# Norm scales of seven images in the convolution's last step, the eighth's inside the attention, and the attention's buffers cleared by GpSimd

### What is the reference?

```python
def _ln_t(v, eps=1e-05):
    m = jnp.mean(v, axis=-1, keepdims=True)
    s = jnp.var(v, axis=-1, keepdims=True)
    return (v - m) / jnp.sqrt(s + eps)
...
x = x + _L0_conv_ref(_gn(x), L0_conv_W1, ...)
t = _to_tokens(x)
t = t + _L1_attn_ref(_ln_t(t), L1_attn_norm1_g, L1_attn_norm1_b, ...)   # layer_norm again inside, then heads, then MLP
t = t + _L1_ffn_ref(_ln_t(t), L1_ffn_router_w, L1_ffn_w1, ...)
x = _from_tokens(t, x)
```

### Which lines change?

- `norm_scales` and its block are gone. Its arithmetic is split into `variances`, `deviations` and `both_scales`, with two operations fewer for VectorE (the factors 0.5 and 1/128 are folded into others).
- For images 0 to 6 (56 tiles) `variances` stands in the convolution's last step before the last addition to `tok`, and `both_scales` after the last statistics.
- For image 7 (8 tiles) both stand on VectorE in the attention, after `norm(0, 0)` and `norm(0, 1)`; ScalarE's two roots stand after `h_out(1)` of step -1. GpSimd waits for these scales before the residual of image 7.
- GpSimd clears the attention's buffers at the start of its attention program in VectorE's place.
- ScalarE's load of the table for Exp moves from the start of its attention program to behind the two roots.

```diff
@@ -178,6 +178,44 @@
         raw3 = w2T[:, 0:EXPERTS * HIDP]
         r_mean, r_half, r_var = [sb(n, [P, TILES]) for n in ("rmean", "rhalf", "rvar")]
         r_guess = sb("rguess", [P, TILES], mybir.dt.int32)
+        scale_link, var_made, rooted = sem("scale_link"), sem("var_made"), sem("rooted")
+        FIRST_TILES, LAST_TILES = slice(0, (BATCH - 1) * BT), slice((BATCH - 1) * BT, TILES)
+        linked = [0]
+        LAST_SCALED = 2 * 7
+
+        def scale_chain(dve, ins):
+
+            ins.then_inc(scale_link, 1)
+            linked[0] += 1
+            dve.wait_ge(scale_link, linked[0])
+
+        def variances(dve, t):
+
+            dve.drain()
+            dve.tensor_tensor(r_mean[:, t], bst[:, t, 1], bst[:, t, 4], ALU.add)
+            dve.tensor_tensor(r_var[:, t], bst[:, t, 2], bst[:, t, 5], ALU.add)
+            scale_chain(dve, dve.tensor_tensor(r_half[:, t], bst[:, t, 1], bst[:, t, 4], ALU.subtract))
+            scale_chain(dve, dve.scalar_tensor_tensor(r_half[:, t], r_half[:, t], 0.25, r_half[:, t], ALU.mult, ALU.mult))
+            dve.scalar_tensor_tensor(r_var[:, t], r_var[:, t], 1.0 / P, r_half[:, t], ALU.mult, ALU.add).then_inc(var_made, 1)
+
+        def deviations(act, t, k):
+
+            for half in range(2):
+                act.wait_ge(var_made, 2 * k + half + 1)
+                act.activation(r_half[:, t], r_var[:, t], ACT.Sqrt, bias=eps5[:, 0:1]).then_inc(rooted, 1)
+
+        def both_scales(dve, t, k):
+
+            dve.wait_ge(rooted, 2 * k + 1)
+            scale_chain(dve, dve.reciprocal(sc_a[:, t], r_half[:, t]))
+            dve.scalar_tensor_tensor(sc_b[:, t], r_mean[:, t], -0.5, sc_a[:, t], ALU.mult, ALU.mult)
+            scale_chain(dve, dve.tensor_tensor(r_var[:, t], r_var[:, t], sc_a[:, t], ALU.mult))
+            dve.tensor_tensor(r_var[:, t], r_var[:, t], sc_a[:, t], ALU.mult).then_inc(var_made, 1)
+            dve.wait_ge(rooted, 2 * k + 2)
+            scale_chain(dve, dve.reciprocal(sc_c[:, t], r_half[:, t]))
+            scale_chain(dve, dve.tensor_tensor(sc_c[:, t], sc_c[:, t], sc_a[:, t], ALU.mult))
+            scale_chain(dve, dve.scalar_tensor_tensor(sc_d[:, t], r_mean[:, t], -0.5, sc_c[:, t], ALU.mult, ALU.mult))
+
         early = ctx.enter_context(ExitStack())
         w_redT = sb("w_redT", [P, 3 * RED], scope=early)
         w_taps = sb("w_taps", [P, TAPS * P], F32R, scope=early)
@@ in the convolution: ScalarE's step, then VectorE's
                             if g == 3 and has(-1):
                                 keep_conv(n - 1, 1)
+                            if g == 4 and isinstance(n, int) and n == BATCH:
+                                deviations(act, FIRST_TILES, 0)
...
+                            if g == T0_AT[1] - 1 and isinstance(n, int) and n == BATCH:
+                                variances(dve, FIRST_TILES)
                             if g == T0_AT[1] and has(-1):
                                 t0(n - 1, 1)
...
                     images(dve, step)
+                    both_scales(dve, FIRST_TILES, 0)
                     dve.drain()
-        def norm_scales(first, tag):
...
-                        for n, part in enumerate(fold):
-                            part().then_inc(folded, 1)
-                            dve.wait_ge(folded, n + 1)
-                        dve.wait_ge(rooted, 1)
-                        dve.reciprocal(sc_a[:, :], sd[:, :]).then_inc(step, 1)
...
-        norm_scales(True, "_1")
@@ attention, ScalarE
             def act_program(act):
-                act.preload_act_table(ACT.Exp)
                 act.wait_ge(S["bordered"], 1)
...
                         h_out(0)
                         h_out(1)
+                        if n == -1:
+                            deviations(act, LAST_TILES, 1)
+                            act.preload_act_table(ACT.Exp)
@@ attention, GpSimd
             def pool_program(pool, between):
+                pool.memset(hcm[:, 0:WIN], 0.0)
+                pool.memset(hcm[:, WIN + PIX:], 0.0)
+                for s in range(2):
+                    pool.memset(qcm[s][:, 0:WIN], 0.0)
+                    pool.memset(qcm[s][:, WIN + PIX:], 0.0)
+                pool.memset(qmax[:, :, :, :], 0.0)
+                pool.memset(q0[:, :], 0.0)
+                pool.memset(ptb[:, :, :], 0.0)
+                pool.drain()
+                pool.sem_inc(S["bordered"], 1)
...
                             emptied(pool, "Y1", now - 2)
+                        if now == BATCH - 1:
+                            pool.wait_ge(scale_link, LAST_SCALED)
@@ attention, VectorE
             def dve_program(dve, scales_of_first):
-                dve.memset(hcm[:, 0:WIN], 0.0)
-                dve.memset(hcm[:, WIN + PIX:], 0.0)
-                for s in range(2):
-                    dve.memset(qcm[s][:, 0:WIN], 0.0)
-                    dve.memset(qcm[s][:, WIN + PIX:], 0.0)
-                dve.memset(qmax[:, :, :, :], 0.0)
-                dve.memset(ptb[:, :, :], 0.0)
-                dve.memset(q0[:, :], 0.0)
-                dve.drain()
-                dve.sem_inc(S["bordered"], 1)
...
                 norm(0, 0)
                 norm(0, 1)
+                variances(dve, LAST_TILES)
+                both_scales(dve, LAST_TILES, 1)
+                assert linked[0] == LAST_SCALED
```

### What does the profiler show before the change?

One profiled execution on the slowest core, in us unless ns is written; L12 is line 12 of the kernel. 1 busy time (PEld: TensorE's weight loads), 2 busy tenths in 40 slices (PEclk: granted clock), 3 DMA queues, 4 the chain that ended last, 5 costly groups with the idle time before them and its releaser, 6 DMA issues.

```text
span 809.3 us, 19777 instructions
## 1 busy us (share of the span) xinstructions
PE 733.9 (91%) x5201; PEld 626.1 (77%) x5201; DVE 586.9 (73%) x1935; ACT 468.7 (58%) x1254; POOL 429.7 (53%) x486
## 2 busy tenths in 40 slices
PE   3999999378999999977999999999999999999992
PEld 1343333167999999966889889999899989999992
DVE  3698988766888888738678776646446646688886
ACT  4445443157777777545655566676665545666661
POOL 1111211025366667674477776777777754466663
PEclk9999999879999999989999999999999999999997
DMA  7221120020000000000211114323333322456664
GB/s 201 98 69 52 52 78 0 28 112 1 2 1 2 2 2 1 2 0 1 82 55 54 54 51 101 92 81 84 85 83 94 101 70 68 119 152 176 174 190 136
DMA packets 55973, 56.80 MB, mean 70 GB/s; under 512 B 10148, under 2 KB 47556, under 8 KB 55492
## 3 DMA queue, kind: packets, MB, share of 16 engines
q1 hardware_dynamic: 46304, 37.83, 16.9%
q0 software_dynamic: 8448, 17.45, 6.4%
q10 hardware_dynamic: 1124, 0.34, 0.2%
HBM read 32.90 MB, written 22.69 MB: 69 GB/s over the span
## 4 chain that ended last, share of the span: by engine, by line
PE 59%; DVE 10%; ACT 4%; issue 4%; DMA 1%; POOL 1%; DVEq 0%; SPq 0%; POOLq 0%; ACTq 0%
PE bank L1489 10%; PE bank L1461 5%; PE bank L1474 5%; PE bank L1463 5%; PE bank L1462 5%; PE bank L757 3%; PE bank L1799 3%; PE bank L791 2%; PE bank L1446 2%; PE bank L1755 2%; PE bank L820 2%; PE bank L822 2%; PE bank L821 2%; PE bank L798 2%; PE bank L763 1%
## 5 line engine op out<-in xcount | busy, mean ns | idle before, releaser
L1392 POOL DMA_INDIRECT mixed<-yt,sidx x136 | 131.4, 966 | 84.6 <-ACT yt L1547 49.1
L1489 PE MATMUL bank<-w2T,hmt 128*128 (+1 forms) x816 | 114.0, 276 | 0.0
L570 DVE TENSOR_TENSOR res<-bank,norm 128x512 f32<-128x512 f32 x144 | 91.5, 683 | 16.3 <-PE bank L370 13.2
L1489 PEld LDWEIGHTS bank<-w2T,hmt 128*128 128x128 f32 (+1 forms) x816 | 102.3, 192 | 0.1
L1566 DVE TENSOR_TENSOR hm<-bank,sl 128x342 f32<-128x342 f32 x136 | 69.8, 513 | 37.2 <-ACT sl L1514 33.8
L1560 DVE TENSOR_TENSOR xl<-bank,xh 128x128 fp32r<-128x128 f32 x136 | 39.4, 290 | 66.2 <-ACT xh L1509 64.6
L464 POOL TENSOR_TENSOR redu<-redu_full,redu 32x512 fp32r<-32x512 f32 x16 | 20.5, 1280 | 110.0 <-ACT redu L436 110.0
L1243 POOL DMA_INDIRECT xs<-hx,didx x64 | 62.2, 971 | 24.8 <-issue 18.6
L1514 ACT ACTIVATE sl<-bank 128x342 f32<-128x342 f32 x136 | 62.2, 457 | 16.4 <-PE bank L1463 5.9
L370 PEld LDWEIGHTS bank<-redu,w_taps 128*128 128x128 f32 x144 | 26.3, 194 | 57.8 <-DVE res L570 35.9
L370 PE MATMUL bank<-redu,w_taps 128*128 128x512 f32 x144 | 66.4, 508 | 4.4 <-DVE res L570 3.4
(11 more groups left out here) (283 smaller groups left out, 2054.9 us busy)
## 6 DMA issues: line engine op xcount, KB each, us to landing
xg<-xs SPq DMA_DIRECT2D x136, 65.0 KB
res<-mixed SPq DMA_DIRECT2D x14, 512.0 KB, 4.2
xcm<-in_x_by_channel SPq DMA_DIRECT2D x8, 512.0 KB, 5.0
tok<-in_x SPq DMA_DIRECT2D x8, 512.0 KB, 4.1
out<-tok SPq DMA_DIRECT2D x14, 256.0 KB
mixed<-yt,sidx POOLq DMA_INDIRECT x136
w2T<-in_L_ffn_w SPq DMA_DIRECT2D x1, 1536.0 KB, 6.5
raw<-in_L_ffn_w SPq DMA_DIRECT2D x1, 1368.0 KB, 6.1
```

The lines of the kernel that those rows point to most:

```text
L570: dve.tensor_tensor(prod[t].rearrange("p (h w) -> p h w", w=SIDE), tapb[g % TB][:, :].rearrange("p (h w) -> p h w", w=SIDE), norm[s][:, 16 ...
L1392: pool.indirect_dma_start(mixed, bass.IndirectOffsetOnAxis(sidx[n % RY][:, :], 0), yt[n % RY][:, :], None).then_inc(scattered[n % RS], 16)
L1489: ins = pe.matmul(y_bank(n)[:, 0:P], hmt[n % 2][0:m, k, :], w2T[0:m, c], start=(k == 0), stop=(k == len(HT) - 1))
```

### What were the times without the change?

| quantity | value |
|---|---|
| time, median of 3 runs (lowest to highest) | 814.73 us (812.42 to 814.87) |
| the profiled execution's own time | 811.03 us |
| span of the profile | 809.3 us |
| TensorE busy | 733.9 us, 91% |
| VectorE busy | 586.9 us, 73% |
| ScalarE busy | 468.7 us, 58% |
| GpSimd busy | 429.7 us, 53% |
| mean granted TensorE clock | 0.972 of full |
| from 130 to 153 us: TensorE busy, granted clock | 18.94 us, 1.00 |
| from 153 to 165 us | 1.67 us, 0.62 |
| from 165 to 176 us | 9.00 us, 0.80 |
| from 176 to 200 us | 19.55 us, 0.86 |
| from 200 to 260 us | 60.00 us, 1.00 |

### What happened to the run time?

The edit saved 0.51% of the run time.

| | before | after |
|---|---|---|
| median of 7 runs each, us | 813.6 | 809.46 |
| lowest to highest, us | 809.91 to 815.35 | 807.74 to 810.86 |
| ratio after to before, 95% interval | | 0.9949 (0.9928 to 0.9971) |
| the profiled execution: own time, span, us | 811.03, 809.3 | 809.58, 807.8 |
| mean granted TensorE clock | 0.972 | 0.975 |

What follows compares the result with a forecast made beforehand. VectorE's serial chain at the hand-over from convolution to attention, with TensorE idle, was taken as the bound. Normalisation 5.6 us earlier less 1.0 given back made 4.6 us, with little counted for clock: 809.8 us, range 806.5 to 812.8.

Steps and rivals of the forecast that it cites:

- First half of the scales off the path: Hand-over to attention: statistics' end to first reciprocal at 156.15 us leaves VectorE's path, 2.7 us; variances fit into a wait.
- The clearing off VectorE: Between scales and first normalisation: about 2.9 of 3.3 us goes; normalisation should start near 156.5 us, 5.6 us earlier.
- The second half of the scales: Hand-over, from 156.15 to 158.85 us: stays on VectorE's path, 2.7 us.
- the block's boundary: Between the scales and the first normalisation: one block boundary remains, some 0.4 us.
- 0.4 to 0.6 us given back: Attention's start: ScalarE's copy waits for GpSimd's clearing to about 159.3 us, though it could start at 158.9.
- The roots of image 7 and the table load make the first copy of the keys 1.5 us late: Attention: roots and 1.28 us load fall in a 1.20 us gap; TensorE paces later copies, so about 0.5 us stays.
- Up to 2 us from the low clock: Hand-over: a shorter TensorE pause may spare time at the low clock, up to 2 us, little of it counted.
- The sum, 4.6 us: Whole kernel: 5.6 us less 1.0 gives 4.6 us, which TensorE, 91% busy behind it, should carry to the end.
- The risk named: Attention's first step: roots, load and slow clearing delay it over 5.6 us, low clock lasts longer: about 818 us; slower 0.04.

Runs made afterwards that it cites:

- all scales in the convolution: Changed kernel with the scales of all 64 tiles formed at the convolution's end, Exp table loaded at the attention's start: 811.77 us, ratio 0.9972.
- large clearings late: Changed kernel with GpSimd's two large clearings (q0 and ptb) held back until image 0 is normalised: 807.77 us, ratio 0.9928.
- clearing alone moved: Kernel before with only the clearing moved from VectorE to GpSimd: 810.86 us, ratio 0.9964.

### Why was the prediction right?

The main cause of the gain is that VectorE's serial chain between convolution and attention, in which TensorE has no work, became shorter. TensorE's first turn of the attention starts 5.63 us after the last statistics instead of 9.91, 4.3 us earlier; at the attention's end 3.8 us of it are left, and the median time fell by 4.1 us (0.51%, interval 0.29 to 0.72%). Five kernels with different hand-overs, the changed one among them, gave leads of 2.1 to 6.4 us at the attention's end and medians lower by 2.3 to 5.9 us, roughly in step with them. The profiled executions alone don't show the lead to the end, as 1.8 to 3.7 us of it is gone behind the attention, where that of the kernel before, one of its fastest, had a higher granted clock for a while; and at like granted clocks the gain is 2.9 us, so a part of the 4.1 may be clock.

- **First half of the scales off the path, 2.7 us forecast.** Right. The variances ran in VectorE's wait before the last addition, and the first reciprocal came right behind the last statistics instead of 2.73 us later. With all scales formed behind the last statistics instead, the kernel took 811.77 us against 809.46, and the first turn came 1.7 us later.
- **The clearing off VectorE, 2.9 us forecast, normalisation at 156.5 us.** Right as a start: 156.49 us. The second half of the scales took 2.53 us instead of 2.70, and the block's boundary 0.40. Counted from the last statistics, normalisation starts 5.9 us earlier (forecast 5.6).
- **0.4 to 0.6 us given back, because ScalarE's copy waits for the clearing.** This step failed. The copy waited for TensorE; the clearing was done at 158.82 us, and a copy that nothing held would have started at about 158.9 (2.4 us behind the normalisation's start, as before). What gave time back was that GpSimd's two clearings of 1,024 elements a partition held two of VectorE's normalisations, the second for 2.15 us and the third, over the same stretch, for 1.96, where one takes 0.34. That is 1.6 us at the first turn, three times the forecast. The proof is the run in which only these two clearings wait until image 0 is normalised: no normalisation over 0.37 us, the first turn 1.6 us earlier, 807.77 us. There the normalisations stood at the block's start beside the weight loads as in the changed kernel, so neither of these is the cause. With the clearing back on VectorE none was held either (810.05 us). This fits a sentence of the Trainium skill, SBUF — State Buffer, section "SBUF: two separate sides": GpSimd and a VectorE instruction in a 2-port mode share a pair of ports, and the loser "fully blocks". The trace of the changed kernel goes beyond it in two points: the hold went through both clearings, one behind the other, and the second normalisation had begun at 156.83 us, just before the first of them (156.98). The section names the other side too: a VectorE instruction with two SBUF inputs conflicts only with a GpSimd instruction that reads SBUF. The trace agrees: while GpSimd cleared from 158.28 to 159.23 in the run with the two clearings held back, a two-input instruction on VectorE took its usual 0.17 us. No run shows that the normalisation runs in a 2-port mode; the traces show only the hold, and that the small clearings, of 32 to 96 elements, held nothing for more than 0.03 us.
- **The roots of image 7 and the table load make the first copy of the keys 1.5 us late, and 0.5 us stays.** The first number was nearly right: the copy comes 5.50 us after the first turn instead of 4.16. What stays is an estimate from the traces, 0.4 to 1.1 us, because the clock mixes in. Between the first turn and the attention's end the lead shrank by 0.5 us in the changed kernel and by 0.7 with the clearing back on VectorE, but by 0.1 with all scales in the convolution, where neither roots nor load stand there; all three had a stretch of low clock between 170 and 180 us (0.80 from 170 to 175 in the changed kernel). In the two kernels without one (1.00 throughout) it grew, by 0.5 us with roots and load (large clearings late) and by 1.5 without (clearing alone moved). The load itself took 1.28 us, as the Trainium skill gives it (ScalarE: Activation LUTs, section "What ACT_TABLE_LOAD costs", about 1.283 us); the further 1.38 us of draining that the section adds to each switch is not seen here, since the root before it ended at 163.46, the load began at 163.48 and ended at 164.76, and the copy started at 164.77.
- **Up to 2 us from the low clock, of which little was counted.** The direction was right. From 165 to 200 us the granted clock rose from 0.84 to 0.90 of full. In the kernel before TensorE came back from its pause at the low level (1.2 GHz) and stayed there to about 169.5 us (0.55 from 165 to 170), in the changed one to about 163 (0.72 from 160 to 165, 1.00 from 165 to 170). The size is only a remainder: 5.9 us of earlier normalisation, less 1.6 for the hold and 0.4 to 1.1 for roots and load, leaves 3.2 to 3.9, and the lead measured at the attention's end is 3.8, so from nothing to some 0.6 us. With the clearing alone moved the clock was 0.93, and a lead of 1.4 us at the first turn grew to 2.9.
- **The sum, 4.6 us, and 809.8 us.** It came to 4.1 us and 809.46 us. From the 814.73 us it started from, 4.6 us gives 810.1; the 0.3 us to 809.8 must be the little that was counted of the clock. What was given back behind the normalisation's start was 1.0 to 1.2 us more than forecast, and ScalarE's first copy came 4.3 us earlier, counted from the statistics, where 5.0 to 5.2 had been forecast. A somewhat earlier normalisation had made up 0.3 of that, and the median of before, remeasured, is 1.1 us lower than the one that the forecast started from. That 809.46 us lies so near 809.8 is therefore in part luck.

The risk named (roots, table load and clearing hold up the first step by more than the whole saving) did exist in kind, but cost about 2.0 to 2.7 us of 5.9.

### What carries over to other kernels?

Where TensorE stands still between two stages, count the serial chain on the other engines: here each microsecond off it was worth about one at the end, though in one kernel of five it was worth two. Work moved from VectorE to GpSimd is not free for VectorE if both then run at once; keep GpSimd's long fills from running beside VectorE work like these normalisations, from SBUF into SBUF, which here was worth another 1.7 us. Work tucked into a later stage might better stand behind that stage's first copies, not before them; no run here tried that.

### What did the runs show of the hardware?

- A VectorE normalisation of 128x128 float32, 0.34 us alone, took 2.15 us beside two GpSimd clearings of 0.94 us each, and ended 0.15 us after them; the one behind it, already in flight, took 1.96. Two clearings queued back to back let VectorE in between them in one run (instructions of at most 1.26 us, the second clearing 1.09 us) and did not in the two others that had them there (2.15 us each). Clearings of 32 to 96 elements held no normalisation visibly (0.37 us at most).
- GpSimd cleared 1,024 float32 elements a partition in 0.94 us, VectorE in 0.91; from the start of one such clearing to that of the next it was 0.90 us on GpSimd and 1.08 on VectorE.
- The start of the attention is sensitive to the clock: a first turn 1.4 us earlier gave 2.9 us at the attention's end, with the granted clock from 165 to 200 us at 0.93 instead of 0.84. Runs of one kernel spread by up to 7.3 us (all scales in the convolution: 806.66 at a mean granted clock of 0.976 to 813.95 at 0.967) and in two variants, of five runs each, by only 1.4 to 1.6 us. The slow runs are mostly those with the lower clock; no run here shows what decides it.
